# Two attentions in one kernel: products with the values two slots behind their exponentials, and the maxima's transfers begun by SyncE

## The diff under test

PV stands two slots behind its exponentials instead of one, in both attentions. The place of the copy of the values into `vpad` ("lay") moves one slot later with it, the wait that guards the buffers of `E` names the same product as before, and each attention ends with the products of two slots instead of one. In the second attention SyncE begins the two DMAs of a group's maxima, at the step that transposes them; in the first, ScalarE still begins its one.

```diff
+LAG = {True: 2, False: 2}
...
             slot = 4 * m + kb
-            load = [Step(k, batch=load_at[slot]) for k in ("load", "lay")
-                    ] if slot in load_at and not (last and load_at[slot] == 2) else []
-            steps += load[0:1]
+            lag = LAG[causal]
+            load, lay = ([Step(kind, batch=load_at[at])] if at in load_at and not (last and load_at[at] == 2) else []
+                         for kind, at in (("load", slot), ("lay", slot + 1 - lag)))
+            steps += load
...
-            if slot > 0 or not first:
-                values = [Step("PV", (slot - 1) // 4, (kb - 1) % 4, use=n) for n in range(1 if causal else 2)]
+            lag = LAG[causal]
+            if slot >= lag or not first:
+                values = [Step("PV", (slot - lag) // 4, (slot - lag) % 4, use=n) for n in range(1 if causal else 2)]
...
-            others += load[1:2]
+            others += lay
...
-    steps = [Step("PV", -1, NB - 1, use=n) for n in range(1 if causal else 2)] + [Step("OT", -1)]
+    steps = [Step("PV", -1, kb, use=n) for kb in range(NB - LAG[causal], NB) for n in range(1 if causal else 2)]
+    steps.append(Step("OT", -1))
...
# ScalarE, send_max
-                        if causal:
-                            act.dma_start(qpad[MAX_ROW:ROWS, (m // 4) % 2, m % 4], mT[:, m % 2, :]
-                                          ).then_inc(g["max_row%d" % (m % 2)], 16)
-                            return
-                        for j in range(2):
-                            act.dma_start(qrow[HALF * j + MAX_ROW2:HALF * j + ROWS2, (m // 4) % 2, 2 * (m % 4):2 * (m % 4) + 2],
-                                          mT[6 * j:6 * j + 6, m % 2, :]).then_inc(g["max_row%d" % (m % 2)], 16)
+                        act.dma_start(qpad[MAX_ROW:ROWS, (m // 4) % 2, m % 4], mT[:, m % 2, :]
+                                      ).then_inc(g["max_row%d" % (m % 2)], 16)
...
-                                    act.wait_ge(g["pv_done"], up("pv_done", step) - 2)
+                                    act.wait_ge(g["pv_done"], up("pv_done", step) - 3 + LAG[causal])
...
-                                late = step
+                                late = step if causal else None
...
# SyncE
+                            elif kind == "mT" and not causal:
+                                sp.wait_ge(g["mT_ready"], thru("mT_ready", step))
+                                apart(sp)
+                                for j in range(2):
+                                    sp.dma_start(qrow[HALF * j + MAX_ROW2:HALF * j + ROWS2, (m // 4) % 2,
+                                                      2 * (m % 4):2 * (m % 4) + 2],
+                                                 mT[6 * j:6 * j + 6, m % 2, :]).then_inc(g["max_row%d" % (m % 2)], 16)
```

## The computation

```python
def _L0_attn_ref(x, Wq, bq, Wk, bk, Wv, bv, Wo, bo):          # first attention
    q = x @ Wq.T + bq ; k = x @ Wk.T + bk ; v = x @ Wv.T + bv  # split in 16 heads of 8
    scores = jnp.einsum('bhqd,bhkd->bhqk', q, k) / jnp.sqrt(jnp.float32(HEAD_DIM))
    scores = jnp.where(mask, scores, jnp.float32(NEG))          # causal
    attn = jax.nn.softmax(scores, axis=-1)
    out = jnp.einsum('bhqk,bhkd->bhqd', attn, v)
    return out @ Wo.T + bo

def _L0_ffn_ref(x, g_info, W_qkv, W_proj, b_proj):             # second attention
    ...                                                         # sim: similarity of q to g, scaled to 0..1
    pos = sim > 0.9
    logits = jnp.einsum('bqhd,bkhd->bhqk', q * scale, k)
    def masked_attn(tok_mask):                                  # 5 register tokens and one class as keys
        l = jnp.where(key_mask[:, None, None, :], logits, -jnp.inf)
        a = jax.nn.softmax(l, axis=-1)
        return jnp.einsum('bhqk,bkhd->bqhd', a, v)
    ...
    return out @ W_proj + b_proj

x = x + _layernorm(_L0_attn_ref(_layernorm(x), ...))
x = x + _layernorm(_L0_ffn_ref(_layernorm(x), ...))
```

## The kernel as it stood

| quantity | value |
|---|---|
| median of 3 runs | 1008.59 us (1006.7 to 1010.57) |
| profiled execution: own time | 1000.05 us |
| profiled execution: span | 998.2 us |
| busy TensorE / VectorE / ScalarE / GpSimd | 792.5 / 723.8 / 605.9 / 321.5 us |
| mean granted clock of TensorE, share of full | 0.929 |

### Profiler output for the unedited kernel

How to read it: one execution, slowest core, us unless ns; L and a number is a source line. 1 busy time by engine, 2 the same in 40 slices (tenths; PEclk the granted TensorE clock), 3 DMA queues, 4 the chain that set the end, 5 groups by cost and what they waited for, 6 DMA issues and landing times. The chain is left out here.

```text
span 998.2 us, 22384 instructions
## 1 busy us (share of the span) xinstructions
PE 792.5 (79%) x6789; PEld 349.5 (35%) x6789; DVE 723.8 (73%) x1374; ACT 605.9 (61%) x1161; POOL 321.5 (32%) x623
## 2 busy tenths in 40 slices
PE   2179998887878888889843389989898889898994
PEld 1034444443444443444322023333333233333332
DVE  3176777885859878586636578898989688888842
ACT  1135666665656666656542067777777677777782
POOL 3243544555445545534433010131313121212020
PEclk9578999998999999899886579999999899999997
DMA  4423502425232242401033300303030303020000
GB/s 126 121 71 72 121 24 60 116 63 128 57 78 78 58 123 66 119 12 51 17 83 101 88 2 3 71 13 71 13 72 13 73 13 72 13 71 13 3 13 11
DMA packets 52017, 59.15 MB, mean 59 GB/s; under 512 B 9062, under 2 KB 43830, under 8 KB 51894
## 3 DMA queue, kind: packets, MB, share of 16 engines
q1 hardware_dynamic: 50844, 56.91, 23.0%
q10 hardware_dynamic: 1056, 0.79, 0.3%
HBM read 29.48 MB, written 27.30 MB: 57 GB/s over the span
## 5 line engine op out<-in xcount | busy, mean ns | idle before, releaser
L945 DVE TENSOR_REDUCE nm<-work 128x2 f32<-128x1024 f32 (+4 forms) x608 | 512.3, 879 | 142.0 <-PE work L678 98.2
L845 ACT ACTIVATE E<-st 128x512 f32<-128x512 f32 (+1 forms) x864 | 452.8, 586 | 162.5 <-PE st L697 85.9
L722 PE MATMUL pv<-E,vpad 128*32 128x256 f32 x2048 | 165.4, 395 | 10.5 <-ACT oT L854 8.7
L676 PE MATMUL work<-kk,qpad 98*128 98x256 bf16 (+3 forms) x512 | 139.1, 313 | 28.9 <-DMA kk<-k_scr 14.9
L703 PE MATMUL st<-qpad,kk 101*128 101x256 bf16 (+3 forms) x512 | 109.5, 312 | 35.0 <-ACT E L845 23.9
L669 PE MATMUL work<-kk,qpad 50*128 50x512 bf16 x512 | 115.4, 405 | 25.1 <-DVE nm L945 15.8
L1104 POOL TENSOR_SCALAR_AFFINE_SELECT E<-E 128x512 f32<-128x512 f32 x128 | 82.1, 642 | 165.2 <-ACT E L845 164.9
L697 PE MATMUL st<-qpad,kk 53*128 53x512 bf16 x512 | 124.6, 388 | 1.5 <-ACT E L845 1.2
L731 PE MATMUL pv<-E,vpad 128*32 128x512 f32 (+3 forms) x1024 | 99.1, 460 | 8.9 <-POOL E L1104 7.2
L678 PE MATMUL work<-tri_sb,id 128*128 128x128 bf16 x512 | 100.8, 225 | 0.0
L1119 POOL CAST nms<-nm 128x16 bf16<-128x16 f32 x64 | 13.1, 205 | 244.5 <-DVE nm L945 244.5
(11 more groups left out here) (134 smaller groups left out, 849.5 us busy)
## 6 DMA issues: line engine op xcount, KB each, us to landing
q_scr<-parts SPq DMA_DIRECT2D x192, 64.0 KB, 2.0
k_scr<-parts SPq DMA_DIRECT2D x192, 64.0 KB, 2.0
qpad<-q_scr SPq DMA_DIRECT2D x64, 192.0 KB, 4.0
kk<-k_scr SPq DMA_DIRECT2D x16, 384.0 KB, 6.5
kk<-k_scr SPq DMA_DIRECT2D x32, 192.0 KB, 5.0
x_all<-x SPq DMA_DIRECT2D x8, 256.0 KB, 5.7
out<-x_all SPq DMA_DIRECT2D x8, 256.0 KB, 2.3
qpad<-mT ACTq DMA_DIRECT2D x64, 6.0 KB
```

Of the source, the lines that this page charges most:

```text
L676: mm = nc.tensor.matmul(o, qpad[0:MAX_ROW, par, c, h, i * 128:(i + 1) * 128], kk[0:MAX_ROW, par, p * S:p * S + keys], start=True, stop=False)
L722: mm = nc.tensor.matmul(pv[32 * h:32 * h + VW, cut], vpad[:, par, kb, 4 * c + h, :], E[:, kb, h, cut], start=(kb == 0 and step.use == 0), ...
L845: nc.scalar.activation(E[:, kb, heads[0]:heads[-1] + 1, 0:queries], src, ACT.Exp, scale=SCALE).then_inc(g["exp_done"], 1)
L945: nc.vector.tensor_reduce(dst, src, AX.X, ALU.max, negate=True).then_inc(g["max_done"], 1)
```

## Measured

Faster: a run takes 2.7% less time than it did.

The changed kernel takes 979.05 us (median of 4 runs, 975.92 to 987.27) against 1007.91 us before: ratio 0.9732, 95% interval 0.9681 to 0.9783. A second comparison on one chip with five rounds gave 983.88 against 1003.15 us: 0.9815, interval 0.9790 to 0.9839. Both say faster, by 19 to 29 us, and they do not quite agree on the size.

A forecast was written before the change was run, and what follows sets the result against it. After the change VectorE limits the second attention; half of its about 62 us idle returns, 31 us, while the first attention's 2 us gained and 2 us lost cancel: 1008.6 - 31 = 978 us, 955 to 999 in 8 of 10 cases.

The forecast's parts named there:

- Step 1: Second attention: ScalarE's two DMAs a group take 1.50 us of queue, 1.10 us idle; over 32 groups 48 or 35 us.
- Step 2: Second attention: PV waits 0.40 us for the previous slot's last exponential, delaying ScalarE's scores; shares the 31 us gain.
- Step 3: First attention: PV waits only 7.2 us for masked exponentials; 2 us gained, 2 us lost for longer ends.
- The way to the other side: SyncE's loads delay maxima (24 us), moved PV costs first attention 1 us per group: 1034 us; slower given 0.08.

## Afterwards

### Why the forecast came out right, and which of its terms did not

The forecast was 978 us, and the kernel took 979.05 us against 1007.91 us before (983.88 against 1003.15 us in a second comparison). The direction and the size were right; the account of where the time would come from was only partly so.

**The main cause.** Two parts of the change make the gain. With the maxima's transfers moved to SyncE and nothing else changed, the kernel took 0.9852 of the time before (15 us less), and the second attention fell from 400.7 to 388.5 us in the trace. With PV two slots behind in the first attention and nothing else changed, it took 0.9918 (8 us less), and over the eight traces used that attention averages 431.7 instead of 441.1 us. Those two together took 980.81 us, beside 983.88 us for the whole change on the same chip. The third part, PV later in the second attention, gives nothing that was measured.

**Step 1: two DMAs a group take 1.5 us of ScalarE's queue, and their idle time comes back in part. Right, but too large.** The mechanism held: with SyncE beginning the two DMAs, ScalarE goes from the copy of the maxima straight on with four exponentials, where before it stood 1.1 us behind its own DMAs. The forecast gave 31 us to the second attention, half of VectorE's idle time. The trace gives 12 us for the transfers alone (388.5 us against 400.7). The size failed because half of VectorE's idle time stands where it does not come back. The forecast put it at about 62 us; in the trace before it is 68.9 us of the 400.7. Of this 17.3 us stand in the last two groups, in which VectorE has one instruction for the row maxima where other groups have seven to nine each, 4.8 us in the group with the loop's jump, and 12.5 us in the first six of the seven groups with the output projection and its statistics, which take 14.0 to 14.4 us before and after the transfers' move. (VectorE is busy 12.1 to 12.2 us in one of these; what limits them is open.) These nine groups gave back 3 us, the other 23 some 9 of their 34 us. In one of those 23 the transfers' move took the group from 12.03 to 11.31 us, and VectorE is then busy 10.97 us of it, 97%; others of them keep about 1 us. The share of idle time over 400 us mixed groups that can give it back with groups that cannot.

**Step 2: TensorE stops for the exponentials of the slot before, the scores behind that PV come late for ScalarE, and the later PV breaks this loop. Wrong: the products hardly stopped, and breaking it was worth nothing.** The forecast's 0.40 us is idle time of the weight load (PEld), not of the products (PE). In the trace before, the product ahead of that PV ended at 729.10 us (ends of products are modelled), and PV's own began at 729.16:
```profile
728.72 0.38 PE L697 MATMUL st<-qpad,kk 53*128 53x512 bf16 x2
...
729.16 0.64 PE L722 MATMUL pv<-E,vpad 128*32 128x256 f32 x8
```
Over the whole trace PV's products of the second attention, first before, then after, had this idle time ahead of them:
```profile
L722 PE MATMUL pv<-E,vpad 128*32 128x256 f32 x2048 | 165.4, 395 | 10.5 <-ACT oT L854 8.7
```
```profile
L728 PE MATMUL pv<-E,vpad 128*32 128x256 f32 x2048 | 166.5, 398 | 2.3 <-ACT E L846 0.6
```
An exponential ended 0.6 us of it before and 0.6 us after; most of it had been the wait for ScalarE's copy of `pv` to SBUF, and that went. Nor did the scores come sooner: ScalarE's idle time that ends with one of them rose from 85.9 to 91.8 us when PV alone was moved, in both attentions; a longer stop of TensorE, told next, may be part of that. With PV later in both attentions and the transfers still on ScalarE, the second attention took 400.9 us, as before. With the transfers on SyncE, the group that step 1 names fell by another 0.3 us (11.31 to 11.00), and VectorE was then busy 99% of it. That small gain was given back: at the jump to the start of the third turn TensorE stopped 6.6 to 7.3 us in each of the four traces with the later PV there and nothing else added, as against 2.8 to 3.2 us in the four without it, and the group with that stop took 19.4 to 20.3 us instead of 15.2 to 16.3. The length of the stop goes with where the loop starts in the instructions, and not with the attention's work: 48 idle instructions ahead of the loop, and nothing else, brought it from 6.91 to 4.12 us. That it is the fetch of instructions is read from the times of an instruction queue's packets of 16,384 bytes: in all nine traces TensorE goes on 1.3 to 2.0 us after a block has come.

**Step 3: in the first attention PV's wait is only 7.2 us, and moving TensorE's work between the slots costs as much as it saves. Right for the middle of the attention and wrong at its ends; this is the term that was mis-sized on the other side.** The forecast booked no net gain there: 2 us won and 2 us lost for the longer ends. The wait did go (8.9 us of idle time before PV, 1.0 us after), and the ends are where the gain was made. Most of the wait sat at the two ends, where little else fills TensorE: the first group, and the last two, for which no maxima are left to compute. In the kernel before, the first PV and a PV near the end of the attention:
```profile
74.31 1.93 PE L731 MATMUL pv<-E,vpad 128*32 128x512 f32 x8 [2.01 <-POOL E L1104]
...
487.07 0.65 PE L731 MATMUL pv<-E,vpad 128*32 128x128 f32 x8 [2.05 <-POOL E L1104]
```
And the first PV with the whole change:
```profile
74.54 1.06 PE L737 MATMUL pv<-E,vpad 128*32 128x512 f32 x8 [0.80 <-POOL E L1105]
```
PV stood waiting for the diagonal blocks, which GpSimd masks after ScalarE's exponential. After the 2.01 us of waiting the same eight products took 1.93 instead of 1.06 us: TensorE was granted the lower clock, 1.2 instead of 2.4 GHz, from 73.9 us on. Over the three traces with PV one slot behind there and five with two, the first group averages 15.3 and 10.5 us, the last two together 22.8 and 18.1 us: 9.5 us, all of the 9.4 us by which the attention is shorter. The 29 groups between average 402.9 and 403.1 us, so there the moved work did cost as much as it saved. The ends gained more than the waits that the trace before shows in them (some 6 us). The clock had a part in it: over the last two groups the mean granted clock was 0.85 of full in each of the three traces, and 0.91 to 1.00 in the five. How large that part is was not measured.

**The way to the other side** was that SyncE's loads hold up the maxima, at 24 us. It happened, but in few groups: in the trace after, TensorE waited 1.70, 1.08 and 0.80 us in three of them, 3.6 us in all.

So the sum came out by luck: an overestimate in the second attention (31 us forecast, 12 to 15 measured) and an underestimate in the first (0 forecast, 8 to 9 measured) leaned against each other. The two parts that work add to 23 us by their ratios; the whole change was measured at 27 us in one comparison and at 19 us in the other, and what makes these two differ was not settled. Nor is it settled whether the later PV in the second attention costs a little. In all three pairs of kernels that differ in it alone the one with it has the longer median, by 1.5, 3.1 and 6.5 us, but the intervals overlap in each (in the pair of the whole change 0.9706 to 0.9795 without it, 0.9790 to 0.9839 with it).

### What to carry to other kernels

An engine that begins DMAs is busy for as long as it begins them, although no busy time shows it: look for its queue's row in the timeline, and for an instruction of that engine that starts just as the row ends, even where its idle time is put down to another engine. When several engines are near full, size a gain in one group at a time, by what the next engine has left there (0.3 us in the group shown), not by an average of the stage, and set aside the groups in which that engine has little to do. Read from which row an idle time comes: a weight load that waits is not yet a product that waits. And a wait that is small in the sum can be worth more than its length where it stands at the end of a phase with nothing to fill it, since TensorE may come out of it at the lower clock.

### What the runs showed of the hardware that was not expected

- The jump back to the start of a loop stopped TensorE for 2.8 to 7.3 us in the second attention and for 1.5 to 2.2 us in the first, and in the second the length went with where the loop starts in its instructions: the stop was over after one block of 16,384 bytes where it was short, and only after a second, fetched 4.2 us later in the whole change, where it was long. Behind it the granted clock was the lower one, 1.2 GHz, in the kernel before from 781.70 to 786.70 us; in the whole change PV's eight products took 1.08 instead of 0.64 us there. The Trainium skill says, in "Runtime: NRT & Kernel Launch", section "Instruction fetch mechanics", that instructions are refilled in blocks of 16 KiB and that a taken branch to a place not at hand forces a fetch before execution can go on. The traces agree with both.
- Moving 64 small DMAs from ScalarE's to SyncE's queue, with the data and the transfers unchanged, was worth 12 us of trace time. The Trainium skill says in "Trainium Kernel Development and Optimization", section "Key Constraints", that issuing DMAs from several engines only saves the sequencer's issue time. The traces agree: each pair took about 1.5 us to issue on either queue (1.50 on ScalarE's, 1.53 on SyncE's), and the gain was in whose time that was.
